# One scattered row per token instead of one per expert choice, the last routers moved forward, and three quarters of the expert weights on SyncE's queue

### What is the reference?

```python
x = layernorm(x + attention(x))              # 16 heads, 4 key groups, distance bias, causal
# experts: 32 of width 128, every token takes 6
scores = sigmoid(xf @ gate_w.T)              # best 4 of 8 groups, then the best 6 experts in them
w = w / sum(w) * 2.5
g = einsum('td,eid->tei', xf, w11); u = einsum('td,eid->tei', xf, w33)
y = einsum('tei,te,edi->td', silu(g) * u, c, w22)      # c: the 6 weights of a token, 0 elsewhere
shared = (silu(xf @ sw1.T) * (xf @ sw3.T)) @ sw2.T
x = layernorm(x + y + shared)
```

### What does the change do?

A row now belongs to a token, not to a token and a choice: x1, a base (0), its 6 experts, 6 weights and 6 codes, 275 floats. VectorE writes x1 and the weights straight into the row, which has two buffers by the batch's parity; ScalarE's copies are gone, and all 6 scatters of a token read the same row. So the next x1 of that parity waits until the scatters have read the row. In the expert stage VectorE compares the 6 experts of each row with the slot's expert and sums out the weight and the code (one operation ahead of `ea`, two between `ea` and the copy of the turned `eaT`). Between loop and experts TensorE, ScalarE and VectorE do the last batch's routers before most of the shared expert, and SyncE issues nine of the twelve weight loads as soon as the attention's last norm is done; ScalarE issues the last three after the last gate's exponentials.

```diff
@@ -39,13 +39,14 @@
 RGROUPS, TOPG, TOPK = 8, 4, 6
 ROUTE_SCALE = 2.5
 EPS = 1e-5
-ROW = DIM + 2
+ROW = DIM + 1 + 3 * TOPK
+AT_BASE, AT_EXPERT, AT_WEIGHT, AT_CODE = DIM, DIM + 1, DIM + 1 + TOPK, DIM + 1 + 2 * TOPK
 REGION = P + TOKENS
 SLOTS = TOKENS * TOPK // P + EXPERTS
 W_GROUPS = 4
 W_PARTS = 3
 W_ONE = 3 * INTER * KC
-FIN_STEPS = 17
+FIN_STEPS = 18
 NO_ROW = 1 << 20
 LN_STEPS = 10
 GATE_STEPS = 24
...
@@ -143,9 +144,9 @@
         attn_T = [sb(f"attn_T{i}", [P, KC, SEQ]) for i in range(2)]
         xn = [sb(f"xn{i}", [P, 2, DIM]) for i in range(2)]
         resid = sb("resid", [P, 2, DIM])
-        x1 = [sb(f"x1_{i}", [P, 2, DIM]) for i in range(2)]
+        rows = [sb(f"rows{i}", [P, 2, ROW]) for i in range(2)]
+        x1 = [rows[i][:, :, 0:DIM] for i in range(2)]
         x1T = [sb(f"x1T_{i}", [P, KC, SEQ]) for i in range(2)]
-        rows = sb("rows", [P, 2, TOPK, ROW])
         codes = sb("codes", [P, TILES, TOPK], I32)
         empty = sb("empty", [P, ROW])
         sh_g = [sb(f"sh_g{m}", [P, 512]) for m in range(2)]
...
@@ -167,13 +168,12 @@
         top_idx = sb("top_idx", [P, 2, 8], U32)
         top_sum = sb("top_sum", [P, 2])
         top_inv = sb("top_inv", [P, 2])
-        weight = sb("weight", [P, 2, TOPK])
         onehot = sb("onehot", [P, 2, TOPK, EXPERTS])
         picked = sb("picked", [P, 2, TOPK, EXPERTS])
         chosen = sb("chosen", [P, 2, EXPERTS], BF16)
         seen = [[sb(f"seen{i}{j}", [P, EXPERTS], BF16) for j in range(2)] for i in range(2)]
         rank = sb("rank", [P, 2, TOPK])
-        position = sb("position", [P, 2, TOPK], I32)
+        position = [sb(f"position{i}", [P, 2, TOPK], I32) for i in range(2)]
         cnt_i = sb("cnt_i", [P, EXPERTS], I32)
         cnt_s = sb("cnt_s", [P, EXPERTS], I32)
         per_e = sb("per_e", [P, EXPERTS])
...
@@ -184,6 +184,8 @@
         fin = sb("fin", [P, 8])
         shift = sb("shift", [P, P])
         again = sb("again", [P, SLOTS])
+        wide_e = sb("wide_e", [P, P])
+        slot_e = sb("slot_e", [P, SLOTS])
         out_row = sb("out_row", [P, UNROLL], I32)
         rows_of = sb("rows_of", [P, EXPERTS])
         rows_here = sb("rows_here", [P, EXPERTS])
...
@@ -231,13 +233,16 @@
         f_flat = x1T_all[:].rearrange("p c t -> p (c t)")
         f_out = [f_flat[:, 512 * i:512 * i + 512].rearrange("p (t d) -> p t d", t=2) for i in range(F_DEEP)]
         f_resid = [f_flat[:, 2048 + DIM * i:2048 + DIM * i + DIM] for i in range(F_DEEP)]
-        y_three = [rows[:, i].rearrange("p j n -> p (j n)")[:, 0:3 * DIM] for i in range(2)]
+        ey_all = sb("ey_all", [P, UNROLL * DIM], F32, late)
+        ey = [ey_all[:, DIM * k:DIM * k + DIM] for k in range(UNROLL)]
+        y_three = [ey_all[:, 4 * DIM * i:4 * DIM * i + 3 * DIM] for i in range(2)]
+        pick_of = [sb(f"pick_of{i}", [P, 2, TOPK], F32, late) for i in range(2)]
+        pick = sb("pick", [P, UNROLL, 2], F32, late)
         y_two = [attn_T[i][:, 0, :] for i in range(2)]
         y_one = [attn_T[i][:, 1, :] for i in range(2)]
         f_bn = sb("f_bn", [P, F_DEEP, 2, 6])
         f_mv = sb("f_mv", [P, F_DEEP, 2, 2])
         f_small = sb("f_small", [P, F_DEEP, 8, 2])
-        ey = [rows[:, k // 4, k % 4, 0:DIM] for k in range(UNROLL)]
 
         bank = [ctx.enter_context(nc.psum_tensor(f"bank{i}", [P, 512], F32)) for i in range(8)]
         S_BANK, T_BANK, O_BANK, KV_BANK, Q_BANK = bank[0:3], bank[3:5], bank[5], bank[6], bank[7]
...
@@ -266,8 +272,8 @@
         x1_kept = [sem(f"x1_kept{i}") for i in range(2)]
         logits_ready, gate_exp, gate_step, ranks_ready = (
             sem("logits_ready"), sem("gate_exp"), sem("gate_step"), sem("ranks_ready"))
-        picks, rows_copied, codes_copied, scattered = (
-            sem("picks"), sem("rows_copied"), sem("codes_copied"), sem("scattered"))
+        picks, codes_copied = sem("picks"), sem("codes_copied")
+        scattered = [sem(f"scattered{i}") for i in range(2)]
 
         counts_ready, fin_step, pads_written = sem("counts_ready"), sem("fin_step"), sem("pads_written")
         sh_up, sh_silu, sh_act, sh_down, sh_added = (
...
@@ -324,6 +330,14 @@
                         step(k, turn)
             for s in range(SLOTS - UNROLL, SLOTS + 2):
                 step(s % UNROLL, Turn(eng, s // UNROLL, s))
+
+        def load_weights(eng, i):
+
+            eng.wait_ge(normed, 2 * BATCH)
+            n = EXPERTS * W_ONE // (W_GROUPS * W_PARTS)
+            for j in range(W_PARTS * i, W_PARTS * i + W_PARTS):
+                eng.dma_start(expert_w[:, n * j:n * j + n], expert_weights[:, n * j:n * j + n]
+                              ).then_inc(late_loaded[i], 16)
 
         @block.sync
         def _(sp):
...
@@ -397,7 +411,7 @@
 
             def keep_x1(b, par):
                 sp.wait_ge(x1t_copied, b + 1)
-                sp.dma_start(x_sum[:, bass.ds(2 * b, 2), :], x1[par][:]).then_inc(x1_kept[par], 16)
+                sp.dma_start(x_sum[:, bass.ds(2 * b, 2), :], x1[par]).then_inc(x1_kept[par], 16)
                 sp.dma_start(x1T_all[:, :, bass.ds(b * SEQ, SEQ)], x1T[par][:]).then_inc(x1_kept[par], 16)
 
             def body(b, par, h, one_behind, two_behind, ahead, two_ahead):
...
@@ -417,10 +431,13 @@
 
             attention_loop(sp, body)
 
-            sp.wait_ge(normed, 2 * BATCH)
+            load_weights(sp, 0)
+            load_weights(sp, 1)
             keep_x1(BATCH - 1, 1)
+            load_weights(sp, 2)
             sp.wait_ge(pads_written, 16 * (BATCH + 1))
-            sp.wait_ge(scattered, 16 * 2 * TOPK * BATCH)
+            for i in range(2):
+                sp.wait_ge(scattered[i], 16 * 2 * TOPK * BATCH // 2)
             sp.wait_ge(fin_step, FIN_STEPS + 3)
 
             def load_slot(s, k, turn):
...
@@ -638,27 +655,28 @@
             ranks(last_b - 1, 0)
             shared_up(0, 0)
             shared_up(0, 1)
+            turn_x1(last_b, 1)
             shared_up(1, 0)
+            gate(last_b, 1)
             shared_down(0)
-            turn_x1(last_b, 1)
             shared_up(1, 1)
-            gate(last_b, 1)
+            ranks(last_b, 1)
             shared_up(2, 0)
-            shared_down(1)
-            ranks(last_b, 1)
-            shared_up(2, 1)
 
             pe.wait_ge(picks, 2 * BATCH)
             pe.matmul(LOGITS[:, 0:EXPERTS], ones_b[:], seen[0][0][:], start=True, stop=True).then_inc(counts_ready, 1)
-            shared_up(3, 0)
-            shared_down(2)
+            shared_up(2, 1)
+            shared_down(1)
 
             pe.wait_ge(fin_step, FIN_STEPS)
             pe.transpose(Q_BANK[0:1, SEQ:SEQ + P], fin[:, 6:7], ident)
             pe.matmul(Q_BANK[0:1, SEQ + P:SEQ + P + SLOTS // PACKED], fin[:, 7:8],
                       cst[:, C_PACK:C_PACK + SLOTS // PACKED], start=True, stop=True)
+            pe.transpose(Q_BANK[:, P:2 * P], wide_e[:], ident)
             pe.transpose(Q_BANK[:, 0:P], shift[:], ident).then_inc(counts_ready, 1)
+            shared_up(3, 0)
             shared_up(3, 1)
+            shared_down(2)
             shared_down(3)
             pe.wait_ge(fin_step, FIN_STEPS + 3)
             pe.wait_ge(sh_added, TILES)
...
@@ -807,13 +825,6 @@
                 act.wait_ge(logits_ready, b + 1)
                 act.activation(e_neg[:].rearrange("p t e -> p (t e)"), LOGITS,
                                ACT.Exp, scale=-1.0).then_inc(gate_exp, 1)
-
-            def copy_x1_rows(b, par, t):
-
-                act.wait_ge(x1_ready, 2 * b + 2)
-                need(act, scattered, 16 * 2 * TOPK * b)
-                act.activation(rows[:, t, :, 0:DIM], x1[par][:, t, :].unsqueeze(1).to_broadcast([P, TOPK, DIM]),
-                               ACT.Copy).then_inc(rows_copied, 1)
 
             def body(b, par, h, one_behind, two_behind, ahead, two_ahead):
                 o = 1 - par
...
@@ -837,8 +848,6 @@
                             ln_first_root(b - 1)
                         if g == 3 and u == 1 and one_behind:
                             copy_x1t(b - 1, o, h - 1 + par)
-                        if two_behind and (g, u) in ((2, 3), (3, 3)):
-                            copy_x1_rows(b - 2, par, g - 2)
 
             split_q(0)
             split_k(0)
...
@@ -857,25 +866,16 @@
             last_b = BATCH - 1
             gate_exps(last_b - 1)
             ln_first_root(last_b)
-            act.wait_ge(normed, 2 * BATCH)
-            n = EXPERTS * W_ONE // (W_GROUPS * W_PARTS)
-            for i in range(W_GROUPS * W_PARTS):
-                act.dma_start(expert_w[:, n * i:n * i + n], expert_weights[:, n * i:n * i + n]
-                              ).then_inc(late_loaded[i // W_PARTS], 16)
             shared_silu(0, 0)
             shared_silu(0, 1)
-            for t in range(2):
-                copy_x1_rows(last_b - 1, 0, t)
+            copy_x1t(last_b, 1, last_b // 2)
             shared_silu(1, 0)
-            copy_x1t(last_b, 1, last_b // 2)
+            gate_exps(last_b)
+            load_weights(act, W_GROUPS - 1)
             shared_silu(1, 1)
```

(95 more changed lines are left out.)

### What does the profiler show before the change?

The page is one execution under the profiler, slowest core; times in us unless marked ns, Lnnn a source line. Parts: engine busy times, 40 slices in busy tenths (PEclk is TensorE's granted clock), DMA queues, the critical chain, the costliest instruction groups (busy, mean ns, idle before and its releaser), DMA issues.

```text
span 669.1 us, 12468 instructions
## 1 busy us (share of the span) xinstructions
PE 513.5 (77%) x2805; PEld 385.6 (58%) x2806; DVE 327.9 (49%) x1502; ACT 345.2 (52%) x1085; POOL 224.5 (34%) x248
## 2 busy tenths in 40 slices
PE   5288787568285676858596699899999999996582
PEld 3166565446163454535254378687877878775462
DVE  3146768366383775847425333333333333333396
ACT  1177878457373674935133046555655656545033
POOL 0000000603306024242462525455555555555000
PEclk9679998868688796977887999999999999999598
DMA  4877597737263271221796245444544555430893
GB/s 123 206 193 214 123 266 183 196 92 162 87 140 117 84 168 64 72 72 63 274 421 256 96 108 148 127 133 137 151 136 136 142 148 151 142 87 17 355 417 107
DMA packets 66969, 105.63 MB, mean 158 GB/s; under 512 B 9189, under 2 KB 52970, under 8 KB 65392
## 3 DMA queue, kind: packets, MB, share of 16 engines
q1 hardware_dynamic: 51696, 64.31, 35.8%
q0 software_dynamic: 10752, 25.29, 10.9%
q10 hardware_dynamic: 4480, 15.57, 6.0%
HBM read 62.92 MB, written 42.21 MB: 157 GB/s over the span
## 4 chain that ended last, share of the span: by engine, by line
PE 47%; DVE 17%; issue 12%; DMA 7%; ACT 5%; another core or an unknown queue 5%; SPq 2%; ACTq 1%; POOL 1%; DVEq 1%; POOLq 0%
PE bank L680 16%; PE bank L696 8%; PE bank L672 4%; PE bank L520 3%; DVE s_neg L975 3%; PE bank L631 2%; ACT probs L779 2%; DMA k_scratch<-k_lo 2%; DMA k_pack<-k_scratch 2%; PE bank L622 2%; PE bank L688 2%; PE bank L490 1%; PE bank L507 1%; PE bank L458 1%
## 5 line engine op out<-in xcount | busy, mean ns | idle before, releaser
L1334 POOL DMA_INDIRECT expert_out<-rows,out_row x128 | 125.8, 983 | 112.5 <-issue 79.3
L779 ACT ACTIVATE probs<-s_neg,m_neg 128x128 f32<-128x128 f32 (+1 forms) x256 | 113.8, 447 | 59.5 <-DVE m_neg L975 50.9
L1321 POOL DMA_INDIRECT routed<-rows,position x96 | 93.6, 975 | 134.0 <-DVE e_one L1061 66.2
L680 PE MATMUL bank<-expert_w,xgT 128*128 x512 | 134.3, 385 | 3.6 <-issue 2.9
L975 DVE CUSTOM_DVE_ANT_0 s_neg<-bank,bias_sb 128x128 f32<-128x128 f32 (+1 forms) x256 | 78.4, 354 | 74.4 <-PE bank L490 36.3
L680 PEld LDWEIGHTS bank<-expert_w,xgT 128*128 128x128 f32 x512 | 87.2, 190 | 23.6 <-issue 9.0
L900 ACT ACTIVATE rows<-bank,xg 128x256 f32<-128x256 f32 x128 | 60.7, 474 | 54.4 <-PE bank L696 52.1
L1249 DVE TENSOR_TENSOR out_row<-xg,again 128x1 int32<-128x1 f32 x128 | 21.5, 168 | 137.1 <-ACT eg L894 124.2
L696 PE MATMUL bank<-expert_w,eaT 128*128 x256 | 78.2, 387 | 7.2 <-DVE eaT L1258 4.8
L490 PE MATMUL bank<-k_pack,q_pack 128*128 128x256 f32 (+1 forms) x128 | 59.6, 472 | 22.0 <-DMA k_pack<-k_scratch 11.4
L504 PE MATMUL bank<-cst,probs 128*128 128x128 f32 x256 | 42.9, 294 | 31.0 <-ACT probs L779 20.9
(11 more groups left out here) (150 smaller groups left out, 722.2 us busy)
## 6 DMA issues: line engine op xcount, KB each, us to landing
xg<-routed SPq DMA_DIRECT2D x128, 129.0 KB
expert_w<-expert_weights ACTq DMA_DIRECT2D x12, 1024.0 KB, 31.4
expert_w<-expert_out SPq DMA_DIRECT2D x16, 768.0 KB
q_pack<-q_scratch SPq DMA_DIRECT2D x32, 256.0 KB, 4.7
routed<-empty SPq DMA_DIRECT2D x8, 516.0 KB, 13.0
k_pack<-k_scratch SPq DMA_DIRECT2D x16, 256.0 KB, 7.0
xt<-xT SPq DMA_DIRECT2D x9, 256.0 KB, 7.1
q_scratch<-q_hi SPq DMA_DIRECT2D x8, 256.0 KB
```

The costliest lines, as they stand in the source:

```text
L680: last = pe.matmul(S_BANK[k % 2][:, 0:2 * INTER], xgT[k % 4][:, c, :], w13_sb[c][:, bass.ds(e, 1), :].rearrange("p a n -> p (a n)"), start ...
L779: act.activation(probs[g % 2][qb][:, 2 * pair + r, :], s_neg[u][:, r, 0:n], ACT.Exp, bias=m_neg[:, u, r:r + 1], scale=-1.0, accum_out=row_ ...
L1321: pool.indirect_dma_start(routed, bass.IndirectOffsetOnAxis(ap=position[:, t, j:j + 1], axis=0), rows[:, t, j, :], None).then_inc(scattere ...
L1334: pool.indirect_dma_start(expert_out, bass.IndirectOffsetOnAxis(ap=out_row[:, k:k + 1], axis=0), ey[k], None, bounds_check=TOKENS * TOPK - ...
```

### What were the times without the change?

| what | value |
|---|---|
| time, median of 3 (lowest to highest) | 671.25 us (665.05 to 672.35) |
| the profiled execution's own time, and its span | 670.96 us, 669.1 us |
| busy: PE, VectorE, ScalarE, GpSimd | 513.5, 327.9, 345.2, 224.5 us |
| end of the last output projection of the loop (L542) | 316.5 us |
| first transposes of expert rows (L672) | 389.13 us |
| PE busy from 300 to 345, 345 to 380, 420 to 500 us | 33.03, 27.35, 75.84 us |
| expert stage, by the page: mean of the VectorE add to `out_row` (L1249) | 168 ns, 128 times |

### What happened to the run time?

Change in run time: +1.6%.

| | before | changed |
|---|---|---|
| time, median (lowest to highest) | 670.09 us (663.37 to 672.35) | 680.17 us (677.15 to 682.53) |
| ratio of the means, 95% interval | | 1.0164 (1.0128 to 1.0199) |
| span of the profiled execution | 669.1 us | 679.5 us |
| end of the last output projection | 316.5 us | 317.5 us |
| first transposes of expert rows | 389.13 us | 388.02 us |

So of the 10.4 us between the two spans 1.0 had come up by the end of the loop, the stage between loop and experts gave back 2.1 (72.6 to 70.5 us), the expert stage took 12.2 (226.5 to 238.8 us, first transposes to last down product), and the end gave back 0.7. The loss is in the expert stage. The 1.0 us is not the loop's: the first batch's output projection ended at 76.7 us against 74.5, and from there to the last one the changed kernel took 240.8 us against 242.0.

What follows compares the result with a forecast made beforehand. It took engines waiting on one another to bound the loop, the last scatter the middle stage, and nearly gapless TensorE the experts. 671 - 6 - 8 + 1 = 658 us, 8 in 10 between 645 and 668.

Steps and rivals of the forecast that it cites:

- -6 us for ScalarE's copies in the loop: Attention loop: 18 us of ScalarE's x1 copies leave, only part of it on the path, taken as 6 us gained.
- -8 for the stage between loop and experts: Between loop and experts: last scatter issued near 370 and TensorE's shared work ending earlier, so the experts start 8 us earlier.
- +1 for the experts: Expert stage: two more small VectorE operations per slot, about 0.17 us each, and rows 6.6% longer add 1 us.
- the slack just holds it: Expert stage: the copy of the turned activations slips about 0.4 us, which its 0.6 us before the product just holds.
- The strongest way to the other side: Expert stage: VectorE overruns the slack, 0.2 us per slot, 26 us, ending at 683 us; slower by over 1%: 0.10.
- the two forecast gains: Attention loop 6 us faster, and experts starting 8 us earlier after the stage between.
- The longer rows: Expert stage: rows 6.6% longer, covered by the 1 us added for the whole stage.
- The other step held: Attention loop: x1 finds the scatters of two batches ago done, since 12 scatters of 1.27 us fit a batch.
- the last scatter end the stage: Between loop and experts: the last scatter, issued at 379.47, ends the stage; TensorE's shared work ends little later, both must move.
- The wait of the last layer norm for the scatters: Between loop and experts: the last layer norm waits for batch 5's late scatters; the cast following them starts at 333.68.
- mostly go: Between loop and experts: ScalarE's 9.0 us of weight issue move to SyncE, mostly removing TensorE's 5.2 us wait behind them.

### Why was the prediction wrong?

658 us and faster were forecast; the change made the kernel 1.6% slower, 680.17 us. The sum was -6 us for ScalarE's copies in the loop, -8 for the stage between loop and experts, +1 for the experts.

**The main cause: the expert stage lost 12.2 us, not 1.** The prediction compared the delay of the copy of `eaT` (0.4 us) with its distance to the product that reads it (0.6 us) and took what was left for slack. The delay was sized well (0.27 us at the median of all slots, 0.35 and 0.41 at the two slots of eight that count) and the product was indeed hardly ever late. The step that failed is "the slack just holds it": the slack was already in use. TensorE's instruction stream waits for `eaT`, then passes on the down product and a transpose, and at every fourth slot loads a word of expert numbers into a register before the next gate and up product can be given out. At the fifth of every eight slots the gate and up product started 1.14 us behind the end of the copy in the kernel before and 1.22 us in the changed one, while the work ahead of it on TensorE lasted until 1.30 us behind the copy before and only until 0.94 us after the change. With `eaT` 0.59 us ahead of its product the load was just hidden there (a step of 1.63 us from the fourth to the fifth slot); with 0.24 us the step took 2.02 us, and the step from the eighth to the next first grew as much, 12.3 us in the whole stage. Three runs show it. With the load of one of the two words moved ahead of the wait, that step went from 2.02 back to 1.63 us and the other stayed. With `eaT` copied ahead of the two small operations, rows and operations otherwise as in the changed kernel, the stage took 227.9 us (226.5 before, 238.8 changed) and the kernel 1.0043 times the kernel before. And two idle operations of that size, put into the kernel before with nothing else of the change, made it 1.0124 times as long, again in those two steps.

The Trainium skill, in "Perfetto Trace Analysis", section "Sequencer Loop", says that the sequencer pushes engine instructions into a queue and executes control instructions itself. That agrees: the trace shows the load on TensorE's sequencer (48 loads of 0.30 to 0.58 us), the gap carries no releaser, only "issue" (28 waits, 10.8 us), and half of the gaps vanished (14 waits, 6.9 us) when one of the two loads moved.

**The strongest way to the other side was near, but for another reason.** It had every slot 0.2 us longer because VectorE's chain overruns: 26 us, 683 us. The time came close to that by luck: the stage lost 12.2 us and not 26, six steps of eight grew by 0.02 us at most, the wait for `eaT` fell from 4.8 to 2.5 us, and the rest of the nearness is that the two forecast gains mostly failed to come.

**The longer rows cost nothing visible.** With rows 6.6% longer and `eaT` copied first the expert stage was 1.4 us longer than before; no more than that can be theirs in it.

**The loop: -6 was forecast, about -1.4 measured.** That the copies stood on ScalarE without idle time ahead of them did not mean that the path ran through them. From the end of the first batch's output projection to that of the last the changed kernel took 240.8 us, and four variants with the same loop 239.7 to 240.6 (mean of the five 240.2); two profiles with the loop of before took 242.0 and 241.2. With the copies of six batches cut to one column in the kernel before, it took 240.1 us, and the kernel as a whole gained 0.5% (0.1 to 0.9), about 3.4 us. So the term was about four times too large by the loop's own length, and about twice by that total. That the loop ended 1.0 us later in the changed kernel's profile comes from the start ahead of it: the first batch's output projection ended anywhere from 72.8 to 76.7 us in the eight profiles. The other step held: inside the loop the new x1 never waited for the scatters of two batches ago.

**Between loop and experts: -8 was forecast, -2.1 measured.** Two more profiles with this stage as it was before took 71.9 and 71.3 us where the first took 72.6, so the gain may be as small as 0.8 us; the changed stage took 70.5 or 70.6 us in three. The prediction let the last scatter end the stage. That step failed: the last scatter moved 3.2 us earlier, to 376.24 (near 370 was forecast), but the first expert rows had landed 4.0 us ahead of the first expert transposes before and 6.1 us in the changed kernel. Both times TensorE was still at the shared expert, whose last product ended 0.56 us ahead of those transposes. The wait of the last layer norm for the scatters was foreseen and cost TensorE 2.0 us. The other step that failed is that the 5.2 us behind ScalarE's weight issue would "mostly go": they were replaced by 6.9 us ahead of the last gate, which the trace puts down to ScalarE's copy of the last x1. That copy started 0.02 us behind TensorE's own signal for the transposes that it copies, 11.4 us after the end that the profile models for them, so the delay lay ahead of ScalarE. With all loads back on ScalarE the stage took 71.2 us against 70.5, so moving them was worth 0.7 us at most. The Trainium skill, in "DMA: Bandwidth & Descriptors", section "Issuing engines are not separate DMA queues", says that starting transfers from several engines saves only the time it takes to start them. The trace agrees: ScalarE's 9.0 us of issue were freed, and the stage could not use them.

**Open:** why TensorE's signals came so late in this stage. With the weights loaded later the signal of the transposes still came 9.7 us behind their modelled end, with none in flight, so it does not take the weight transfers; an order of the instructions without these delays was not tried.

### What carries over to other kernels?

The distance between a copy and the operation that reads it need not be free slack: the instruction stream of the reading engine may live on it, to get through register loads before the engine runs dry. Before adding even 0.2 us ahead of such a copy, look for register loads behind the wait, and put the copy before work that nothing waits for, or the register load ahead of the wait. A periodic gap with "issue" as its only releaser, at the period of a register load, is the mark of this here, and the trace lists the loads themselves under the source line that makes them.

### What was not expected of the hardware?

- On TensorE the stretch from the end of the copy of `eaT` to the start of the next slot's gate and up product, with a register load in it, was 1.21 us in one slot of the changed kernel (482.42 to 483.63); the load alone took 0.37 us of it. The down product and the transpose cover 0.70 us of the stretch (482.66 to 483.36), and the last 0.27 us are idle. The kernel before, with 0.59 us of lead, had about 0.16 us to spare by the modelled ends (1.30 less 1.14 us): 0.25 us less lead cost 0.20 us per load.
- A pause of ScalarE need not be its own. In the stage between loop and experts it stood still for up to 9.7 us with its inputs ready by TensorE's modelled ends, but each of these pauses ended 0.02 us behind a semaphore signal of TensorE. Those signals came 8.5 and 11.4 us behind the modelled ends in the changed kernel, and 3.8, 9.7 and 12.1 us with the weights loaded later; for the shared-expert products that followed at 358.5, 362.3 and 365.8 us in the changed kernel it was 0.02 us.
